# A four-layer kernel: key and value work, router products, dummy products and the last expert stage rearranged

## The chip, the cores and the metric

The kernel runs on one core of a Trainium2 chip, as one launch. A core has five engines with queues of their own, tied by semaphores: TensorE (PE; products, into PSUM), VectorE (DVE), ScalarE (ACT), GpSimd (POOL), and SyncE (SP), which here issues transfers. PSUM has eight banks of 512 fp32 columns. The metric is the device time of one execution in microseconds (us), as a median over runs; less is better.

## The reference, cut to what matters

Eight sublayers stand one after the other on `x` (8 batches of 128 tokens, 256 wide). Each adds `f(layernorm(x))` to `x`. All arithmetic here is fp32 unless said.

- Layer 0: retention-like attention with group norm; an FFN with emulated fp8.
- Layer 1: attention with 16 heads of 8 over a context; an FFN with a weight and rank-16 corrections from 2 of 8 experts.
- Layer 2: attention with 32 heads of 8 in which queries and keys are normalized per head:

```
q = x @ Wq.T;  k, v from context @ Wk.T, context @ Wv.T
q = q * rsqrt(mean(q*q) + 1e-6);  k likewise          # per head
out = softmax(q @ k.T * 8**-0.5) @ v
```

  and a mixture of experts: each token goes to 2 of 8 experts (width 640, weights from sigmoid scores), and all go through 2 shared ones.
- Layer 3: attention with clipped scores; a mixture as in layer 2 (width 176, softmax weights, a sigmoid share on the shared part):

```
topk_w, topk_i = top_k(router(x), 2);  weights normalized to sum 1
out = sum_e weight_e * (silu(x Wg_e) * (x Wu_e)) Wd_e + share * shared(x)
```

## The kernel before, in words

Each sublayer is a function with one block; in it every engine has its own list of instructions, in an order written out by hand. A block ends with a barrier of all engines. `keep_busy(bank, n)` (line 1102) issues n dummy products of 128x128 whose result is not used.

*Layer-1 attention* (`l1_attention`). Scores are computed in 64 steps of 4 heads; a step is a score product set (line 861), an exponential on ScalarE (948) and products with the values (876), with denominators every second step (886). The maximum that a row subtracts comes from *probes* (839): score products whose maxima VectorE takes (981), which are turned, split in parts on GpSimd and written by SP into a row of the operand (`load_max`, line 742). Probes run ahead of the scores by a number of sets that `probed(n)` gives (line 705). Eight sets, each followed by two dummies, come before step 0. Keys and queries go through DRAM.

*Layer-1 FFN* (`l1_ffn`). 14 dummies, transposes of the normalized rows (`turn_xn`, 1112), copies on ScalarE (`copy_xnT`), low-rank and router products (1168), 22 dummies while VectorE routes (1024 to 1054) and weights the low-rank rows (1209), their transposes (1173), and output products (1181, 1182). SP loads the layer-2 attention's weights meanwhile (1152 to 1154).

*Layer-2 attention* (`l2_attention`). Key products of the context (1267), copies and squares on ScalarE; query products (1282); per head a sum of squares (1414), ln and exp on ScalarE (1372, 1374), and a Newton step on VectorE (1423 to 1429); keys scaled on GpSimd (1259), queries on VectorE (1434); transposes; value products (1293) copied into padded tiles by VectorE (1455); queries masked per head group (1398, 1463). Then 16 units of scores (1327), exponential (1404), products with values (1340).

*The mixtures* (`moe_ffn`, twice). Dummies, transposes, router products (1737) into bank 7, then the shared experts in 8 *pieces* of 256 tokens and one shared expert: `up(p, k)` (1750), silu on ScalarE (1931), gate times up on VectorE (`hidden`, 2059), `down(p)` (1764), addition to `x` (2069). Meanwhile VectorE picks two experts (1024 to 2003), TensorE ranks the tokens (`ranks`, 1773 and 1775), VectorE computes each token's slot (`slots`, 2024 to 2052), and GpSimd scatters the rows into slots in DRAM (1696, 1719). After `before` pieces come 23 tiles of 128 slots, each with one expert: rows turned (1787), gate and up (1798 or 1811), down (1845 or 1823), the result copied by ScalarE (1943) and stored. The remaining pieces follow. Layer 2 holds the weights as the stationary operand (`shape.held`: VectorE copies them, 2098) and has `before=5`; layer 3 is `by_token`, with `before=6`: its rows carry the number of their place, two row buffers, and GpSimd scatters each result to its token (1712). At the end SP loads the results (1670) and VectorE adds them, weighted (2087).

A last block stores `x` (2583).

What sets the order around the change: TensorE's written list; SP's list, in which a wait holds back all later transfers; and VectorE's list, where routing, slots and hidden products stand behind each other.

## Time and profile before

| | us |
|---|---|
| median of 3 runs | 937.58 (932.97, 937.58, 950.75) |
| the profiled execution | 939.82 |
| its span, first to last instruction | 938.0 |
| TensorE busy, products | 830.1 (88%) |
| VectorE busy | 499.0 (53%) |
| ScalarE busy | 299.8 (32%) |
| GpSimd busy | 215.5 (23%) |
| mean granted clock of TensorE | 0.953 of full |

Stages, by the first normalization of each: layer-1 attention from 137, its FFN from 313, layer-2 attention from 345, its FFN from 434, layer-3 attention from 718, its FFN from 801, the store from 932.

How to read it. Times in a trace are us from the start of the span. A *timeline* row has start, length, engine, line of the kernel, operation, output and input, shapes, count, and in brackets the idle time of the engine just before and what ended it. A row of *busy time by stretch* has from:to, length, busy us (and instructions) of PE, PEld (weight loads), DVE, ACT, POOL, then the granted clock, the busy share of the 16 transfer engines, and GB/s. A row of *groups by line* has line, engine, operation, shapes, count, busy us, mean ns of one, and idle time before. The clock of TensorE has two levels, 2.4 GHz (1.00) and 1.2 GHz (0.50). Products are pipelined, so a busy TensorE need not be at its peak.

### The profile page before, as it was taken

Reading aid. Unit: us, or ns where it says so; the run is one execution under the profiler, and the core shown is the slowest. Engines: PE = TensorE matmul, PEld = TensorE weight load, DVE = VectorE, ACT = ScalarE, POOL = GpSimd, SP = SyncE. Lnnn points to the kernel's source line nnn. Section 1 sums busy time; section 2 is a strip of 40 time slices with the busy share of each in tenths; the row PEclk is TensorE's granted clock in tenths of the full one; section 3 lists DMA queues with packets and bytes.
Section 4 is the critical chain, followed back from the end, with each engine's and each line's share of the span. In section 5 each row is a group of like instructions: output and inputs, shape, how many; then the busy total and the mean of one; then the engine's idle time right before and its main releaser. Section 6 shows DMA issues by size and latency. Waiting matters only on the chain. (4 is left out here: it accounts for less than half of the span.)

```text
span 938.0 us, 16909 instructions
## 1 busy us (share of the span) xinstructions
PE 830.1 (88%) x6685; PEld 639.8 (68%) x6685; DVE 499.0 (53%) x1059; ACT 299.8 (32%) x479; POOL 215.5 (23%) x232
## 2 busy tenths in 40 slices
PE   4886767999999789898999999999998887898995
PEld 3673365444444677566888999999986566786764
DVE  4896886558783459245413332333126599543324
ACT  3245712335556125652111121222113332112330
POOL 1000000348879202000140000000061100253550
PEclk9998898679999999998999999999999999799998
DMA  7803317224300100003991011110032000732324
GB/s 232 253 10 102 94 30 188 68 53 127 76 3 2 57 1 1 2 3 122 389 402 51 29 35 46 35 45 29 23 91 69 0 3 1 212 102 79 105 89 140
DMA packets 63984, 79.71 MB, mean 85 GB/s; under 512 B 8787, under 2 KB 57155, under 8 KB 62627
## 3 DMA queue, kind: packets, MB, share of 16 engines
q1 hardware_dynamic: 58995, 68.08, 23.3%
q0 software_dynamic: 3408, 9.32, 2.9%
q10 hardware_dynamic: 1504, 1.25, 0.4%
q8 instruction: 54, 0.88, 0.4%
q14 instruction: 23, 0.19, 0.1%
HBM read 54.61 MB, written 23.61 MB: 83 GB/s over the span
## 5 line engine op out<-in xcount | busy, mean ns | idle before, releaser
L1811 PE MATMUL PS<-XN,arena 128*128 128x128 f32 x920 | 106.5, 275 | 0.0
L1811 PEld LDWEIGHTS PS<-XN,arena 128*128 128x128 f32 x920 | 104.6, 192 | 0.1
L1750 PE MATMUL PS<-XNT,arena 128*128 128x256 f32 x448 | 104.1, 390 | 0.5 <-ACT arena L1943 0.5
L981 DVE TENSOR_REDUCE arena<-PS 128x2 f32<-128x512 f32 x128 | 82.0, 685 | 29.6 <-PE PS L839 29.0
L1750 PEld LDWEIGHTS PS<-XNT,arena 128*128 128x128 f32 x448 | 87.3, 196 | 13.2 <-ACT arena L1943 0.9
L948 ACT ACTIVATE arena<-PS 128x1024 f32<-128x1024 f32 x64 | 65.2, 1024 | 65.6 <-PE PS L861 60.8
L1102 PE MATMUL PS<-ident 128*128 128x128 f32 x546 | 72.0, 290 | 11.6 <-PEq L2578 10.9
L795 POOL TENSOR_TENSOR arena<-arena 128x1024 f32<-128x1024 f32 x32 | 75.1, 2354 | 29.8 <-PE PS L886 27.5
L1102 PEld LDWEIGHTS PS<-ident 128*128 128x128 f32 x546 | 69.3, 206 | 14.7 <-issue 13.0
L2059 DVE TENSOR_TENSOR arena<-CTX,PS 128x256 f32<-128x256 f32 x56 | 23.4, 421 | 96.8 <-ACT CTX L1931 96.7
L2124 DVE TENSOR_TENSOR XN<-CTX,PS 128x640 f32<-128x640 f32 x23 | 18.9, 822 | 102.2 <-ACT CTX L1956 102.2
L122 POOL TENSOR_TENSOR rstd<-vareps,minus_half 128x4 f32<-128x4 f32 x16 | 18.1, 1132 | 233.1 <-DVE vareps L109 233.1
L1726 POOL DMA_INDIRECT arena<-slot_results,arena x16 | 15.2, 949 | 200.3 <-DMA slot_results<-CTX 195.7
L839 PE MATMUL PS<-arena 73*128 73x256 bf16 x256 | 49.6, 304 | 10.2 <-DMA arena<-scr_q 5.1
L1931 ACT ACTIVATE CTX<-PS 128x256 f32<-128x256 f32 x56 | 21.4, 384 | 113.5 <-PE PS L1750 113.5
L1764 PE MATMUL PS<-arena 128*128 128x256 f32 x224 | 51.3, 380 | 2.8 <-DVE arena L2059 2.8
L1823 PE MATMUL PS<-arena,XN 128*128 x230 | 53.5, 379 | 0.0
L1764 PEld LDWEIGHTS PS<-arena 128*128 128x128 f32 x224 | 42.2, 190 | 9.6 <-DVE arena L2059 4.0
L1823 PEld LDWEIGHTS PS<-arena,XN 128*128 128x128 f32 x230 | 42.0, 190 | 4.8
L876 PE MATMUL PS<-arena 128*32 128x256 f32 x512 | 44.4, 421 | 0.1
L1956 ACT ACTIVATE CTX<-PS 128x640 f32<-128x640 f32 x23 | 16.2, 704 | 88.4 <-PE PS L1811 88.4
L861 PE MATMUL PS<-arena 76*128 76x256 bf16 x256 | 42.9, 295 | 1.2 <-DMA arena<-arena 1.2
(312 smaller groups left out, 1380.4 us busy)
## 6 DMA issues: line engine op xcount, KB each, us to landing
arena<-in_l2f_gate_up SPq DMA_DIRECT2D x10, 1280.0 KB
arena<-in_l2f_down SPq DMA_DIRECT2D x10, 640.0 KB
scr_k<-arena SPq DMA_DIRECT2D x24, 192.0 KB, 2.5
arena<-scr_k SPq DMA_DIRECT2D x8, 576.0 KB
arena<-scr_q SPq DMA_DIRECT2D x24, 192.0 KB
arena<-in_l3f_gate_up SPq DMA_DIRECT2D x10, 352.0 KB
named_rows<-arena SPq DMA_DIRECT2D x1, 2955.5 KB, 27.5
arena<-named_rows SPq DMA_DIRECT2D x23, 128.5 KB, 2.1
```

The costliest lines, as they stand in the source:

```text
L795: nc.gpsimd.tensor_tensor(ES[:, q % 2, :, :], E[:, first, :, :], E[:, first + 1, :, :], ALU.add).then_inc(sum_ready, 1)
L839: t = nc.tensor.matmul(PS[:, n % 2, tc * POS:(tc + 1) * POS], QS[b % BUFS][0:MAX_ROW, k, tc * P:(tc + 1) * P], KS[b % BUFS][0:MAX_ROW, k, ...
L861: t = nc.tensor.matmul(PS[:, 2 + 2 * (n % 2) + j // 2, (j % 2) * POS:(j % 2 + 1) * POS], KS[b % BUFS][0:STACK_ALL, h, c * P:(c + 1) * P], ...
L876: t = nc.tensor.matmul(PS[32 * j:32 * j + 32, 6 + b % 2, 0:POS], VZ[b * PC + c][:, g * P + 32 * j:g * P + 32 * j + 32], E[:, n % 4, j, :], ...
L948: nc.scalar.activation(E[:, n % 4, :, :].rearrange("p (a b) t -> p a (b t)", a=2), PS[:, 2 + 2 * (n % 2):4 + 2 * (n % 2), :], ACT.Exp, sca ...
L981: nc.vector.tensor_reduce(MX[:, b, PC * k:PC * k + PC], PS[:, (RING * (2 * b + k // HH) + k % HH) % 2, :].rearrange("p (c s) -> p c s", c=PC),
L1102: nc.tensor.matmul(T.PS[:, bank, 0:P], T.ident[:, :], T.ident[:, :], start=True, stop=True)
L1750: t = nc.tensor.matmul(PS[:, up_bank(n), half * QUARTER:(half + 1) * QUARTER], WSGU[p // 4][:, c, half * cols + starts[k]:half * cols + st ...
L1764: t = nc.tensor.matmul(PS[:, down_bank(p), b * D:(b + 1) * D], HT[p % 2][:, k, b * S:(b + 1) * S], WSD[p // 4][:, k, :], start=(k == 0), s ...
L1811: i = nc.tensor.matmul(HELD_GU[t % 2][:, j * P:(j + 1) * P], HELD[t % 2][j // chunks][:, c, j % chunks * P:(j % chunks + 1) * P], ROWST[:, ...
L1823: i = nc.tensor.matmul(PS[:, y_bank(t), 0:D], GHT[:, t % 2, k, :], WD[:, bass.ds(expert[t], 1), k, :], start=(k == 0), stop=(k == chunks - 1))
L2059: nc.vector.tensor_tensor(HT[p % 2][:, k, :], SILU[:, n % 2, :], PS[:, up_bank(n), QUARTER:2 * QUARTER], ALU.mult).then_inc(h_ready, 1)
```

## The change

- Layer-1 attention: 40 instead of 20 dummies before the probes, 6 more before step 0, and two behind each probe set of steps 0 to 4. `probed` gives its four extra sets in steps 1 to 4 instead of 4, 8, 12 and 16. The layer-2 weights are loaded here, behind batch 6's loads.
- Layer-1 FFN: the layer-2 key and value products, the squares and sums, the scaled keys (GpSimd) and the value tiles (now ScalarE) are made here, in place of the 36 dummies. A class `L2Keys` holds the shared parts.
- Layer-2 attention: starts from scaled keys; query work in halves; 6, 18 and 8 dummies; the second half's query transposes and masks stand behind score unit 1.
- Mixtures: one dummy behind each of the first eight transposes and five after all; VectorE copies half of the turned rows; a router product pair set behind each of the first eight product pairs of `up(0, 0)` and `up(0, 1)`; up products wait for their own weights alone. In layer 2 the first two hidden products stand inside the choice of experts.
- Layer-3 mixture: `before=7`; ranks and `down(0)` after piece 1's up products; other PSUM banks (`up` in three, `down` in two); four row buffers; each row also carries its weight, which ScalarE applies as it copies the result; a buffer is reloaded once its result is copied; results gathered in one transfer per two batches, added unweighted; each two batches stored by SP as soon as they are final, inside the block.

```diff
-        return min(PROBE_STEPS, n + 1 + STEPS_H + 4 + min(n // 4, 4)) if n >= 0 else STEPS_H + 4
+        return min(PROBE_STEPS, n + 1 + STEPS_H + 4 + min(n, 4)) if n >= 0 else STEPS_H + 4
...
+                if b == B - 2:
+                    sp.dma_start(T.l2_wkv, T.dram["l2_wkv"].rearrange("(c p) o -> p c o", c=DC)).then_inc(T.l2_w_in, 16)
...
-            keep_busy(nc, T, 0, 20)
+            keep_busy(nc, T, 0, 40)
             pe.wait_ge(const_in, 32)
...
+            keep_busy(nc, T, 6, 6)
             for n in range(B * STEPS_B):
                 scores(n // STEPS_B, n % STEPS_B)
                 for m in range(probed(n - 1), probed(n)):
                     probes(m)
+                    if n <= 4:
+                        keep_busy(nc, T, 7, 2)
...
+            if c == 0 and busy_bank is not None:
+                keep_busy(nc, T, busy_bank, 1)
...
 def l1_ffn(nc, T, sem):
...
-            keep_busy(nc, T, 7, 14)
...
+            keys(0)
+            keys(1)
+            keys(2)
             turn_xn(nc, pe, T, xn_ready, xn_turned)
+            keys(3)
...
-            keep_busy(nc, T, 3, 22)
+            for p in range(4):
+                values(p)
             for b in range(B):
                 pe.wait_ge(t_ready, b + 1)
+                if b % 4 == 0:
+                    pe.wait_ge(v_ready, 4 * (b // 4 + 1))
...
+            value_tiles(0)
             act.wait_ge(gap_ready, 1)
             nc.scalar.activation(R.gap, R.gap, ACT.Exp).then_inc(exp_ready, 1)
+            for p in range(1, 4):
+                value_tiles(p)
             for k in range(2):
                 act.wait_ge(t_turned, k + 1)
...
 def l2_attention(nc, T, sem):
...
+            turn_heads(KN, 0, 0, k_turned)
+            turn_heads(KN, 0, 1, k_turned)
+            keep_busy(nc, T, 7, 6)
...
+            turn_x(0)
+            queries(0)
+            turn_x(1)
+            queries(1)
+            pe.wait_ge(kT_ready, 2 * DC)
+            keep_busy(nc, T, 0, 18)
             pe.wait_ge(q_ready, 4)
             turn_heads(QN, 4, 0, q_turned)
+            keep_busy(nc, T, 0, 8)
...
                 scores(n)
+                if n == 1:
+                    pe.wait_ge(q_ready, 8)
+                    turn_heads(QN, 4, 1, q_turned)
...
                 nc.scalar.activation(E[:, n % SLOTS].rearrange("p j g n -> p j (g n)"), PS[:, 0:4, :], ACT.Exp, scale=SCALE).then_inc(exp_ready, 1)
+                if n == 1:
+                    masked_queries(1)
...
 def moe_ffn(nc, T, sem, name, shape, d_gate_up, d_down, d_router):
...
-                if t >= 2:
-                    sp.wait_ge(rows_turned, t - 1)
+                if t >= n_rows:
+                    sp.wait_ge(rows_turned, t - n_rows + 1)
                 if shape.by_token:
...
+                        sp.wait_ge(y_ready, t - n_rows + 1)
...
+            for g in range(B // 2):
+                sp.wait_ge(final_ready, g + 1)
+                sp.dma_start(T.out[2 * g:2 * g + 2].rearrange("b p d -> p b d"), X[:, 2 * g:2 * g + 2, :]).then_inc(T.out_stored, 16)
...
-            turn_xn(nc, pe, T, xn_ready, xn_turned, source=XROWS)
+            turn_xn(nc, pe, T, xn_ready, xn_turned, source=XROWS, busy_bank=7)
+            keep_busy(nc, T, 7, 5)
...
+                        if p == 0 and k < 2:
+                            route((4 * k + 2 * half + c))
                 t.then_inc(up_mm, 1)
...
-                        if k == 0 and p > first:
+                        if k == 0 and p > first and p != 1:
                             down(p - 1)
-                    if p == shape.slots_after:
+                    if p == 1:
                         ranks()
+                        down(0)
...
-            pe.wait_ge(x_done, 2 * before)
+            if not shape.by_token:
+                pe.wait_ge(x_done, 2 * before)
...
+                if shape.by_token:
+                    nc.scalar.activation(Y[t % n_y], PS[:, y_bank(t), 0:D], ACT.Copy, scale=LOADED[:, t % n_rows, D + 1:D + 2]).then_inc(y_ready, 1)
+                    return
...
+            if shape.held:
+                hidden(0, 0)
...
+            def routed_pair(g):
+                dve.wait_ge(gathered[g], 16)
+                pair = slice(2 * g, 2 * g + 2)
+                steps.mark(nc.vector.tensor_tensor(X[:, pair, :], X[:, pair, :], PAIRED[:, pair, 0, :], ALU.add))
+                steps.settle()
+                nc.vector.tensor_tensor(X[:, pair, :], X[:, pair, :], PAIRED[:, pair, 1, :], ALU.add).then_inc(final_ready, 1)
...
-    moe_ffn(nc, T, sem, "l3f", MoeShape(L3_SI // L3_I, L3_I, False, before=6, slots_after=0, by_token=True),
+    moe_ffn(nc, T, sem, "l3f", MoeShape(L3_SI // L3_I, L3_I, False, before=7, slots_after=0, by_token=True),
...
-                for b in range(0, B, 2):
-                    sp.dma_start(out[b:b + 2].rearrange("b p d -> p b d"), T.X[:, b:b + 2, :]).then_inc(stored, 16)
-                sp.wait_ge(stored, 16 * (B // 2))
```

## Rows read from the trace of the kernel before

**Rows 1.** Busy time by stretch: three of layer-1 attention, one of the end.

```profile
150.00:160.00 10.00, 4.89 (x25) 4.03 (x24) 3.32 (x6) 0.00 (x0) 0.00 (x0) 0.66 0.83 220
170.00:200.00 30.00, 29.23 (x169) 12.07 (x168) 15.28 (x25) 9.71 (x12) 12.63 (x13) 0.50 0.20 47
210.00:312.00 102.00, 94.55 (x1034) 48.37 (x1034) 69.97 (x120) 57.11 (x68) 83.94 (x75) 1.00 0.19 48
917.40:924.20 6.80, 5.87 (x28) 4.83 (x27) 2.42 (x7) 0.77 (x2) 0.00 (x0) 1.00 0.98 301
```

**Rows 2.** Timeline of TensorE, layer-1 attention: first probes, first scores.

```profile
155.22 1.01 PE L839 MATMUL PS<-arena 73*128 73x256 bf16 x4 [5.11 <-DMA arena<-scr_q]
168.27 0.60 PE L861 MATMUL PS<-arena 76*128 76x256 bf16 x4 [1.17 <-DMA arena<-arena]
```

**Rows 3.** Timeline of ScalarE, layer-1 exponentials: steps 0, 10, 24 and 32.

```profile
168.91 1.02 ACT L948 ACTIVATE arena<-PS 128x1024 f32<-128x1024 f32 x1 [6.03 <-PE PS L861]
201.00 1.02 ACT L948 ACTIVATE arena<-PS 128x1024 f32<-128x1024 f32 x1 [2.66 <-PE PS L861]
231.42 1.02 ACT L948 ACTIVATE arena<-PS 128x1024 f32<-128x1024 f32 x1 [0.30 <-PE PS L861]
247.46 1.02 ACT L948 ACTIVATE arena<-PS 128x1024 f32<-128x1024 f32 x1 [0.30 <-PE PS L861]
```

**Rows 4.** Groups by line: the head maxima of VectorE.

```profile
L981 DVE TENSOR_REDUCE arena<-PS 128x2 f32<-128x512 f32 x128 | 82.0, 685 | 29.6 <-PE PS L839 29.0
```

**Rows 5.** Timeline of TensorE, dummy products (L1102, two instructions each), two stages.

```profile
325.40 5.07 PE L1102 MATMUL PS<-ident 128*128 128x128 f32 x44
434.26 6.06 PE L1102 MATMUL PS<-ident 128*128 128x128 f32 x28 [1.61 <-PEq L2578]
```

**Rows 6.** Timeline of TensorE, layer-1 FFN: low products, then first output products.

```profile
321.62 3.94 PE L1168 MATMUL PS<-arena,XNT 128*128 128x136 f32 x32 [0.88 <-ACT XNT L1121]
333.18 1.13 PE L1181 MATMUL PS<-arena,XNT 128*128 128x256 f32 x4
```

**Rows 7.** Timeline of layer-2 attention up to its first scores.

```profile
345.57 7.14 PE L1267 MATMUL PS<-arena,CTXT 128*128 128x256 f32 x32 [1.76 <-PEq L2578]
349.75 2.51 DVE L113 TENSOR_SCALAR XN<-X,mv,rstd 128x256 f32<-128x256 f32 x7
365.16 0.33 ACT L1372 ACTIVATE arena<-arena 128x128 f32<-128x128 f32 x1
367.28 1.42 DVE L1434 TENSOR_TENSOR arena<-PS,arena 128x256 f32<-128x256 f32 x4
369.54 2.42 ACT L1398 ACTIVATE arena<-PS,arena 128x512 f32<-128x512 f32 x4 [3.71 <-PE PS L1301]
374.55 1.14 PE L1327 MATMUL PS<-arena 32*128 32x512 f32 x8 [0.28 <-DVE arena L1455]
```

**Rows 8.** Timeline of the layer-2 FFN: router products, first up products, chosen experts.

```profile
443.00 3.74 PE L1737 MATMUL PS<-arena,XNT 128*128 128x8 f32 x32 [0.79 <-ACT XNT L1121]
446.59 10.57 PE L1750 MATMUL PS<-XNT,arena 128*128 128x256 f32 x40
451.39 0.23 DVE L2003 TENSOR_TENSOR arena<-arena 128x64 f32<-128x64 f32 x1
```

**Rows 9.** Timeline of TensorE, layer-3 FFN: router, first up products, first row tile.

```profile
809.78 5.02 PE L1737 MATMUL PS<-arena,XNT 128*128 128x9 f32 x32 [0.79 <-ACT XNT L1121]
814.65 5.74 PE L1750 MATMUL PS<-XNT,arena 128*128 128x256 f32 x16
852.24 0.44 PE L1787 MATMUL PS<-ident,arena 128*128 128x128 f32 x2 [0.97 <-DVE X L2069]
```

**Rows 10.** Timeline of the end: last result copy, routed results, output stores.

```profile
912.66 0.38 ACT L1943 ACTIVATE arena<-PS 128x256 f32<-128x256 f32 x1 [1.72 <-PE PS L1845]
923.71 7.30 DVE L2087 SCALAR_TENSOR_TENSOR X<-arena,X 128x256 f32<-128x256 f32 x16
933.15 1.96 SPq L2583 DMA_DIRECT2D out_x<-X  x4
```

More of the change, by code:

```diff
@@ L1210, in _ @@
                                         over_last(CW[:, b, :], RANK), ALU.mult).then_inc(t_ready, 1)
+            for h in range(2):
+                L2K.mean_squares(nc, dve, 0, h, k_squared, sums, ms_ready, 0)
+            for h in range(2):
+                L2K.newton(nc, dve, steps, 0, h, h, root_ready).then_inc(krms_ready, 1)
             for k in range(4):
@@ L1911, in _ @@
             down_tile(SLOT_TILES - 1)
-            pe.wait_ge(y_ready, SLOT_TILES)
+            if not shape.by_token:
+                pe.wait_ge(y_ready, SLOT_TILES)
             shared_pieces(before, pieces)
@@ L1997, in _ @@
             steps.settle()
-            top_two(nc, steps, R)
+            first_max(nc, steps, R.scores, R.top[:, 0, :], R.onehot[:, 0], R.tie, R.priority)
+            steps.mark(nc.vector.scalar_tensor_tensor(out=R.scores, in0=R.onehot[:, 0], scalar=-1e30, in1=R.scores,
+                                                      op0=ALU.mult, op1=ALU.add))
+            if shape.held:
+                hidden(0, 0)
+            steps.settle()
+            first_max(nc, steps, R.scores, R.top[:, 1, :], R.onehot[:, 1], R.tie, R.priority)
+            if shape.held:
+                hidden(0, 1)
             steps.mark(nc.vector.memset(CHOSEN[:, B, :], 0.0))
@@ L2074, in shared_pieces @@
                     for k in range(chunks):
-                        hidden(p, k)
+                        if p or k >= 2 or not shape.held:
+                            hidden(p, k)
                         if k == 1 and p > first:
@@ L2135, in _ @@
             dve.wait_ge(x_done, 2 * (pieces - 1))
+            if shape.by_token:
+                for g in range(B // 2 - 1):
+                    routed_pair(g)
+                add(pieces - 1)
+                dve.wait_ge(x_done, 2 * pieces)
+                routed_pair(B // 2 - 1)
+                return
             routed_results()
```

356 lines of the change are left out of this document (186 added, 170 removed).

## The prediction

> **What bounds the kernel now.** I read the page first, for the busy shares: TensorE leads with 88%, no other engine passes 53%. Then the busy time by stretch, for the clock; then the timelines of the stages that the diff touches; last the chain of waits, which ends in TensorE work and, after the last expert tile, in VectorE's additions. Four places hold time that is not work at full speed.
>
> (a) Layer-1 attention. Over 30 us TensorE is busy 29.23 and its clock stands at 0.50, that is 1.2 GHz; later it holds 1.00 (2.4 GHz) for 102 us [rows 1]. Steps 0 to 10 take 32.1 us, 3.21 a step; steps 24 to 32 take 16.04, 2.0 a step [rows 3]. Before the drop TensorE waited twice for a transfer, 5.11 and 1.17 us [rows 2]; the stretch with the first wait shows a mean clock of 0.66.
> (b) Layer-2 attention spends 29.0 us from its first product to its first scores [rows 7].
> (c) In both expert FFNs the router products, which stream 8 or 9 columns, run alone; the clock is halved right behind: 16 up products take 5.74 us, where 32 of that shape take 7.14 [rows 7, 9], and 40 take 10.57 instead of 8.9 [rows 8].
> (d) At the end 7.30 us of additions and a store behind a barrier follow the last product [rows 10].
>
> **The change, part by part.** All is reckoned against the profiled execution, 939.82 us (span 938.0), 0.2% above the median of the runs, 937.58. A minus is a gain.
>
> *Layer-1 attention, -11.5.* If the clock is full from step 0 on, 24 steps that took 62.5 us take 24 x 2.005 = 48.1: -14.4 [rows 3]. Added: 20 dummies at 44/2 = 22 in 5.07 us, 0.23 each [rows 5], so 4.6 us inside the 5.11 us wait: nothing, and at most 4.6 if the transfer came earlier. Six dummies, 1.4 us, inside the 1.17 us wait: 0.2. The first probes run at full clock; what that saves is between 0 (the max-row transfer still lands when it did) and 1.3; I take 0.6. Steps 1 to 4 now carry two sets of probes and four dummies. From below VectorE bounds them: four maxima of 0.685 [rows 4] are 2.74 us against 2.0, 2.9 us over four steps. From above TensorE: 94.55/102 of 2.0 [rows 1], plus one set at 0.5 (half of 1.01 at half clock [rows 2]), plus 0.92 of dummies is 3.3, 5.1 over four steps. I take 3.3, near the lower end, because the busy row counts overlapping products twice; step 0 adds little. The sets are taken from steps 4, 8, 12 and 16, whose load is in the 2.0. The three layer-2 weight loads that SP now issues here stand ahead of the last two max-row loads; those are wanted eight steps, 16 us, after they can be issued, which hides them; without that cover a step, 2 us, would be at stake. Bounds of the term: -14.4 and -8; without full clock see the rivals.
>
> *Layer-1 FFN, +2.2.* Three sets of key products (24 of the 32 in 7.14 us [rows 7], 5.4 us) stand where 14 dummies (3.2) stood; the transposes behind them end with the normalized rows anyway. The fourth set, 1.8, lies beside ScalarE's copies and moves the low products by some 0.8, to end at 326.4 instead of 325.56 [rows 6]. Then 32 value products (7.1) replace 22 dummies (5.07) while VectorE routes; they end at 333.5. ScalarE must take four value tiles of the last pair before it copies the turned tiles; each costs at most the 0.38 of a 128x256 copy [rows 10] and I take 0.3. So the output products start about 335.4 instead of 333.18 [rows 6]. The key sums on VectorE and the key scaling on GpSimd lie beside those products, about 10 us; both feed only the next stage. Bounds: 0 and +4.
>
> *Layer-2 attention, -5.0.* Gone from the front: key and value products, their copies, squares and tiles. The first half of the normalized rows is there at about 350.9 (the second at 352.26 [rows 7]); transposed and copied, query products run 352.3 to 355.9 (half of 7.14), transposes and copies to 357.6, the second half to 361.2. The squares of the first half now stand on ScalarE behind all four copies, so from 357.6; Ln to scaled queries took 365.16 to 368.70, 3.5 us [rows 7], so these are ready near 363.1. TensorE is then still in 18 dummies (4.1 us) to 365.3; what is late next is the dummies themselves. Eight transposes (1.0) and four masks (2.42) give the first scores at 368.6 instead of 374.55: -6.0. The second half's masks, 2.42, now stand between exponentials 1 and 2; 1.4 of it lies beside products: +1.0. Bounds: -6 and, with the clock halved in the sparse start or a chain 3 us longer, -1.
>
> *Layer-2 FFN, +1.2.* The 14 leading dummies run at half clock, 6.06 us [rows 5], so the normalized rows are already waiting; 13 more at 0.23 are 3.0 on the path, less the 0.79 idle now [rows 8]: the router starts 2.1 to 2.2 later. Mixing costs no product; the 1.7 us of halved clock goes. But the logits come after all the first 16 up products, 5.7 us later, and the experts are chosen 4.9 us after them (446.74 to 451.62 [rows 8]), now with two hidden products of 0.4 between: 458.1, where the rank products began at 457.16. Behind them wait the first down products and then the scatter, which has 25 us of pieces as cover. Bounds: -2 and +3.
>
> *Layer-3 FFN, -4.5.* Half clock costs 1.3 on the router and 2.2 on 16 up products [rows 8, 9]. Here normalized rows pace the transposes, so the dummies between cost nothing and the five behind cost 0.4. Router and first up products end near 817.5, logits 2.7 later; four up products are done at 821.1, with the ranks due at 821.3. From there against the old order: one down product more (1.75), 0.9 later, two down products that wait, by my reckoning, 1.7 together for hidden pieces standing behind the slot computation on VectorE, and the wait of 0.97 for the additions ahead of the first row tile [rows 9] gone. So the tiles begin at about 855.6 instead of 852.24, the row loads being there by about 853.5 since GpSimd's scatter moves only 1.5. The tile loop is TensorE's and keeps its 60.4 us; the weight that ScalarE now applies rides on the copy. The last result copy comes at 916.0. One piece, not two, remains, beside the scatter and gather. The gather ended 11.5 after that copy (912.66 to 924.2 [rows 1, 10]): 927.5. Additions of the last piece and the last pair (at 7.30/16 a row block) end at 930.1; the first three pairs lie beside the gather. The last store started at most 3.4 before the end of the span; here too, and without the barrier ahead: 933.5 against 938.0. Bounds: -8 and -1.
>
> The gather moves 2 MB at 301 GB/s with the transfer engines 0.98 busy [rows 1]; I use that. The Trainium skill (Perfetto Trace Analysis, Engine Utilization) puts the memory's peak at 358 GB/s; by it the gather would be an estimated 1.1 us shorter and the total as much lower. No row here reaches that for this transfer.
>
> Sum: -11.5 + 2.2 - 5.0 + 1.2 - 4.5 = -17.6, so 922.
>
> **The rivals.** Two per cent, about what a measurement of this kernel can tell from no change, lies at 918.8 and 956.3.
>
> R1, the clock still falls and the dummies bring it back within some four steps, as it came back after the first probes: 4 x 1.2 and 18 dummies partly at half clock, +7: 929. Chance 0.10.
>
> R2, the other side: the clock falls at step 0 and stays. Dummies at 0.43 [rows 5] then add 18 x 0.43 = 7.8 us to an engine that has none free (29.23 of 30 [rows 1]). With h steps at half clock the stage changes by 1.2 (h - 10) + 7.8 - 2.3 (the steps 10 to 24 that took 30.4 instead of 28.1 [rows 3]); the other stages give -6.1. Ten steps give 939; from eleven on the kernel is slower than before, from 25 on by over 2%. For it: in those 30 us full work at half clock did not raise it. Against: 102 us in which it never fell. Chance 0.12, 0.04 beyond 2%. The Trainium skill (TensorE: Matmul & The Clock Gate, Part 1) says that the gate's observation runs free of the kernel's start, so the same kernel shows different numbers of slow products from run to run; by that rule R1 and R2 could alternate with the forecast between runs. No run here shows it.
>
> R3, a larger gain: layer-2 FFN begins at full clock, its 14 leading dummies take 3.2 instead of 6.06, rows pace the transposes as in layer 3, and its term becomes -2; the masks hide too: 918. Chance 0.24.
>
> R4, mixing does not do what it says: with the router set among the up products the clock still halves behind them; 1.7 in layer 2, 3 in layer 3: 927. Chance 0.10.
>
> **How the numbers follow.** Forecast 0.44, own range 917 to 928; a quarter of it and three quarters of R3, with a little beyond, lie under 918.8: faster 0.32. Slower 0.05 from R2. The range 912 to 939 reaches from R3's lower bounds to R2 at ten steps.
>
> **What would show it.** Clock 1.00 in the 30 us after the first scores, and step 24 about 50 us after step 0, not 62.5; output products of layer-1 FFN some 2 us later after their stage's start; first scores of layer-2 attention 23 us after its start; no halved clock behind the routers; first row tile 54.5 us after the layer-3 FFN's start, instead of 51.2; the gather, not additions, ending last before the final pair. Wrong would be a clock of 0.5 in layer-1 attention, tiles that wait for row loads (each now waits for the result four tiles back), or scores of layer 2 that wait for masks.

## The result, and the profile after

| | before | changed |
|---|---|---|
| median of 20 runs, us | 943.52 (932.97 to 950.75) | 932.57 (926.18 to 951.78) |
| the profiled execution, us | 939.82 | 926.18 |
| its span; mean clock | 938.0; 0.953 | 924.4; 0.972 |

The ratio is 0.9887, 95% interval 0.9865 to 0.9909: a gain of 1.1%, or 10.7 us, where the forecast of 922 stands for 2.3% of this median. Ratios here leave out executions more than 1.5% above the fastest of their kernel: two of the twenty before and three of the twenty changed. The profiled executions lie 3.7 us below the median before and 6.4 below it changed, where it is the fastest of the twenty. They differ by 13.6 us, and stage by stage (from first normalization to first normalization) they put it here:

| stage | before | changed | measured | forecast |
|---|---|---|---|---|
| layer-0 FFN (not touched) | 71.5 | 73.8 | +2.3 | 0 |
| layer-1 attention | 175.5 | 168.5 | -7.0 | -11.5 |
| layer-1 FFN | 32.8 | 34.6 | +1.8 | +2.2 |
| layer-2 attention | 88.7 | 81.5 | -7.2 | -5.0 |
| layer-2 FFN | 283.5 | 283.4 | -0.1 | +1.2 |
| layer-3 FFN and store | 137.0 | 133.7 | -3.3 | -4.5 |

**Layer-1 attention.** Busy time by stretch of the changed kernel (columns as in [rows 1]):

```profile
155.00:165.00 10.00, 8.28 (x65) 6.24 (x64) 7.23 (x13) 0.31 (x1) 1.11 (x3) 1.00 0.91 248
...
170.00:175.00 5.00, 3.70 (x21) 2.87 (x22) 1.68 (x4) 1.81 (x3) 1.11 (x3) 0.75 0.00 0
175.00:180.00 5.00, 4.28 (x32) 3.19 (x31) 4.33 (x8) 1.75 (x3) 2.34 (x1) 0.91 0.44 108
180.00:300.00 120.00, 113.58 (x1242) 57.67 (x1241) 84.78 (x145) 68.63 (x81) 94.88 (x85) 1.00 0.25 63
```

The clock still falls at the first steps, but for a few us, not for 30 as in [rows 1]. The timeline of TensorE has what goes before and what comes after: the first probes (from here in line 843), the scores of step 0 (865), and behind the scores of step 2 a transpose of maxima and the next probe.

```profile
156.98 0.60 PE L843 MATMUL PS<-arena 73*128 73x256 bf16 x4 [0.39 <-DMA arena<-scr_q]
...
171.15 0.60 PE L865 MATMUL PS<-arena 76*128 76x256 bf16 x4 [2.26 <-DMA arena<-arena]
...
179.06 0.28 PE L851 MATMUL PS<-ident,arena 128*16 128x128 f32 x1 [0.57 <-DVE arena L988]
...
179.71 0.39 PE L843 MATMUL PS<-arena 73*128 73x256 bf16 x2 [0.15 <-DVE arena L997]
```

The 40 dummies do fill the wait that took 5.11 us, 0.39 is left; but the wait at step 0 has grown from 1.17 to 2.26 us [rows 2]. The exponentials of steps 0, 5 and 24, against [rows 3]:

```profile
171.78 1.02 ACT L955 ACTIVATE arena<-PS 128x1024 f32<-128x1024 f32 x1 [8.47 <-PE PS L865]
...
189.45 1.02 ACT L955 ACTIVATE arena<-PS 128x1024 f32<-128x1024 f32 x1 [1.70 <-PE PS L865]
...
226.44 1.02 ACT L955 ACTIVATE arena<-PS 128x1024 f32<-128x1024 f32 x1 [0.30 <-PE PS L865]
```

Steps 0 to 24 take 54.66 us; before it was 62.51, and the forecast said about 50 (its own sum, 48.1 + 3.3, gives 51.4). The excess is at the front: steps 0 to 5 take 17.67, and the 19 behind them 36.99, 1.95 each. VectorE in those steps, maxima of step 2's second set, of both sets of step 3, and of step 4's first set:

```profile
179.59 1.29 DVE L988 TENSOR_REDUCE arena<-PS 128x2 f32<-128x512 f32 x2
181.91 2.48 DVE L988 TENSOR_REDUCE arena<-PS 128x2 f32<-128x512 f32 x4 [1.03 <-PE PS L843]
185.47 1.29 DVE L988 TENSOR_REDUCE arena<-PS 128x2 f32<-128x512 f32 x2 [1.07 <-PE PS L843]
```

VectorE, which was to be the bound, idles 1.03 us ahead of step 3's maxima and 1.07 ahead of step 4's for the next probe, and TensorE in turn waits 0.57 and 0.15 for VectorE: they take turns.

**Layer-1 FFN and layer-2 attention.** First output products of layer-1 FFN (against line 1181 in [rows 6]), then the first and the third score unit of layer-2 attention (against line 1327 in [rows 7]):

```profile
329.47 1.13 PE L1271 MATMUL PS<-arena,XNT 128*128 128x256 f32 x4 [0.49 <-ACT arena L1308]
```

```profile
365.19 1.14 PE L1424 MATMUL PS<-arena 32*128 32x512 f32 x8 [0.29 <-ACT arena L1486]
...
372.40 1.14 PE L1424 MATMUL PS<-arena 32*128 32x512 f32 x8
```

The output products start 21.65 us after their stage instead of 20.39. The first scores come 22.8 us after the start of the stage (342.38): the forecast was 23, before it was 29.0. From first to third unit it takes 7.2 us, before 8.2 (374.55 to 382.78).

**The mixtures.** Layer-2 dummies, first up product, the up products behind the router and the ranks (against [rows 8]); then the same of layer 3 from the up products on, with the first down products (1840) and the first row tile (1863) (against [rows 9]):

```profile
423.90 4.99 PE L1109 MATMUL PS<-ident 128*128 128x128 f32 x28 [1.55 <-PEq L2690]
...
433.76 0.67 PE L1820 MATMUL PS<-XNT,arena 128*128 128x256 f32 x2 [0.21 <-DMA arena<-in_l2f_gate_up]
...
440.77 5.67 PE L1820 MATMUL PS<-XNT,arena 128*128 128x256 f32 x24
446.40 0.44 PE L1849 MATMUL PS<-arena 128*128 128x72 f32 x2
```

```profile
807.02 3.70 PE L1820 MATMUL PS<-XNT,arena 128*128 128x256 f32 x16
...
813.99 3.64 PE L1840 MATMUL PS<-arena 128*128 128x256 f32 x8 [0.81 <-DVE arena L2073]
...
846.38 0.38 PE L1863 MATMUL PS<-ident,arena 128*128 128x128 f32 x2
```

24 up products take 5.67 us in layer 2 and 16 take 3.70 in layer 3: full clock behind the mixed routers. The ranks of layer 2 start 22.5 us after the stage, before 22.7. In layer 3 the halved clock has moved, to behind the ranks: eight down products take 3.64 us where later sets of the same shape take 1.90. The first tile starts 55.7 us after the stage (790.71); forecast 54.5, before 51.2. At the end, the last copy of a result, the first and last additions of gathered rows, and the stores (against [rows 10]):

```profile
906.60 0.48 ACT L2025 ACTIVATE arena<-PS,arena 128x256 f32<-128x256 f32 x1 [1.62 <-PE PS L1923]
```

```profile
914.47 0.69 DVE L2181 TENSOR_TENSOR X<-X,arena 128x512 f32<-128x512 f32 x1 [3.58 <-DMA arena<-token_results]
...
920.36 0.69 DVE L2183 TENSOR_TENSOR X<-X,arena 128x512 f32<-128x512 f32 x1
```

```profile
915.91 5.54 SPq L1735 DMA_DIRECT2D out_x<-X  x4
```

VectorE adds without a gap from 914.47 on, and its last addition ends 3.4 us before the span. From last copy to end it takes 17.8 us, before 25.3.

### The profile page after: what moved, and what is told of

Same layout as the page of the kernel before. It is cut to its first block and busy times, and to the rows that moved or that the text cites. A ratio compares the mean times of both kernels' runs of the same rounds, so it can differ in the third digit from the quotient of the medians.

```text
span 924.4 us, 17153 instructions
## 1 busy us (share of the span) xinstructions
PE 828.3 (90%) x6817; PEld 651.6 (70%) x6817; DVE 496.2 (54%) x1040; ACT 304.8 (33%) x492; POOL 215.9 (23%) x234
## 5 line engine op out<-in xcount | busy, mean ns | idle before, releaser
L1109 PE MATMUL PS<-ident 128*128 128x128 f32 x678 | 92.5, 292 | 9.9 <-PEq L2690 9.2
L1109 PEld LDWEIGHTS PS<-ident 128*128 128x128 f32 x678 | 88.4, 207 | 13.0 <-issue 11.2
L1820 PEld LDWEIGHTS PS<-XNT,arena 128*128 128x128 f32 x448 | 83.8, 191 | 11.3 <-DVE arena L2073 0.4
L843 PE MATMUL PS<-arena 73*128 73x256 bf16 x256 | 44.1, 276 | 5.2 <-DVE arena L997 2.3
L865 PE MATMUL PS<-arena 76*128 76x256 bf16 x256 | 39.5, 277 | 2.3 <-DMA arena<-arena 2.3
L880 PE MATMUL PS<-arena 128*32 128x256 f32 x512 | 40.9, 391 | 0.1
```

The costliest lines, as they stand in the source:

```text
L843: t = nc.tensor.matmul(PS[:, n % 2, tc * POS:(tc + 1) * POS], QS[b % BUFS][0:MAX_ROW, k, tc * P:(tc + 1) * P], KS[b % BUFS][0:MAX_ROW, k, ...
L865: t = nc.tensor.matmul(PS[:, 2 + 2 * (n % 2) + j // 2, (j % 2) * POS:(j % 2 + 1) * POS], KS[b % BUFS][0:STACK_ALL, h, c * P:(c + 1) * P], ...
L880: t = nc.tensor.matmul(PS[32 * j:32 * j + 32, 6 + b % 2, 0:POS], VZ[b * PC + c][:, g * P + 32 * j:g * P + 32 * j + 32], E[:, n % 4, j, :], ...
L1109: nc.tensor.matmul(T.PS[:, bank, 0:P], T.ident[:, :], T.ident[:, :], start=True, stop=True)
L1820: t = nc.tensor.matmul(PS[:, up_bank(n), half * QUARTER:(half + 1) * QUARTER], WSGU[p // 4][:, c, half * cols + starts[k]:half * cols + st ...
```

## The experiments

Fourteen runs of thirteen kernels, each timed beside the kernel before; every ratio is to that. "The list" is TensorE's list of layer-1 attention.

**Which part is worth what.** In *without_attention_1* the list is as before:

```diff
+        return min(PROBE_STEPS, n + 1 + STEPS_H + 4 + min(n // 4, 4)) if n >= 0 else STEPS_H + 4
...
+            keep_busy(nc, T, 0, 20)
...
-            keep_busy(nc, T, 6, 6)
...
-                    if n <= 4:
-                        keep_busy(nc, T, 7, 2)
```

> The changed kernel with the product list of layer-1 attention as before (20 dummies, none before step 0, none in the steps, extra sets in steps 4, 8, 12, 16). Theory 1 (the stage is worth what the two profiles show, 175.5 against 168.5 us): 7 us slower than the changed kernel, about 940 us or 0.996 of the kernel before, with a clock of 0.50 for some 30 us behind step 0. Rival (the clock is lost or kept by chance from run to run, whatever the dummies): the same time as the changed kernel, 0.988.

Measured: 935.16, ratio 0.9948 (0.9906 to 0.9990), so the list is worth about 0.6%, 5.7 us. The rival falls: its 0.988 lies outside the interval. In this profile the clock stood at 0.50 for some 17 us, not 30, and the stage took 171.4 us, not 175.5: the same list as before, another length of the drop.

In *without_layer_2_attention* the functions `l1_ffn` and `l2_attention` are those of before, less the three weight loads:

```diff
+            keep_busy(nc, T, 7, 14)
...
-            keys(0)
-            keys(1)
-            keys(2)
             turn_xn(nc, pe, T, xn_ready, xn_turned)
-            keys(3)
...
+            keep_busy(nc, T, 3, 22)
-            for p in range(4):
-                values(p)
```

> The changed kernel with layer-1 FFN and layer-2 attention as before (key and value products, squares and tiles in layer-2 attention again; the weights still load in layer-1 attention). Theory 1 (the stages add up: +1.8 and -7.2 in the two profiles): 5.4 us slower than the changed kernel, 938 or 0.994 of the kernel before. Rival (1.7 us of the 7.2 were a dip of the clock that the kernel before had only in its profiled run): 3.7 slower, 0.992, and no dip in the profile here.

Measured: 936.73, ratio 0.9951 (0.9907 to 0.9994), 0.6% or 6.0 us. Both stages are to 0.1 us as before, 32.8 and 88.7, the dip with them; scores and values (1346) of the first units on TensorE:

```profile
370.94 1.44 PE L1333 MATMUL PS<-arena 32*128 32x512 f32 x8 [2.51 <-ACT arena L1410]
372.31 3.27 PE L1346 MATMUL PS<-arena 128*32 128x128 f32 x64
...
376.59 1.96 PE L1346 MATMUL PS<-arena 128*32 128x128 f32 x64
```

64 value products take 3.27 us, the next 64 take 1.96. So the rival falls: the dip is there in both profiles of the old order. But the new order is not free of it. Of the fourteen profiles with it, nine have the full clock here, and the stage takes 81.5 to 81.8 us. In five the clock falls behind the first scores, and the stage takes 83.1 in four and 85.8 in one. One of the five is that of *sets_in_the_wait* (below); first, second and third score unit:

```profile
364.11 1.14 PE L1421 MATMUL PS<-arena 32*128 32x512 f32 x8 [0.29 <-ACT arena L1483]
367.34 1.91 PE L1421 MATMUL PS<-arena 32*128 32x512 f32 x8 [2.09 <-ACT arena L1491]
...
372.95 1.14 PE L1421 MATMUL PS<-arena 32*128 32x512 f32 x8
```

There the second unit takes 1.91 us instead of 1.14, and it is 8.8 us from the first to the third instead of 7.2. The end of the dip is a gain in most profiles, not of the order in itself.

In *without_mixtures* the mixtures and the last store are as before:

```diff
-            turn_xn(nc, pe, T, xn_ready, xn_turned, source=XROWS, busy_bank=7)
-            keep_busy(nc, T, 7, 5)
+            turn_xn(nc, pe, T, xn_ready, xn_turned, source=XROWS)
...
-                        if p == 0 and k < 2:
-                            route((4 * k + 2 * half + c))
```

> The changed kernel with both mixtures and the last store as before. Theory 1 (the stages add up: -0.1 in layer 2, -3.3 in layer 3): 3.4 us slower than the changed kernel, 936 or 0.992 of the kernel before. Rival (what the mixing saves is lost again behind the ranks, where the four down products took 3.64 instead of 1.9 us): then layer 3 with its old order is as quick up to the tiles or quicker, first tile 51 us after the start of the stage, and only the tail, 7.5, is lost.

Measured: 934.20, ratio 0.9918 (0.9886 to 0.9949), 0.3% or 2.9 us. The first tile starts 53.6 us after the start of the stage, the rest takes 85.7 us; changed, 55.7 and 78.0. The gain of layer 3 is the tail, as forecast; up to the first tile the old order is 2.1 us quicker here, not the 4.5 that the rival's 51 us gives. The layer-2 mixture took 285.2 us in this profile, 283.4 changed and 283.5 before. The three parts add up to 14.6 us, the whole to 10.7; each has an interval of some 4 us to either side, which covers the difference.

**What the double sets do.** *spread_sets* puts them back to steps 4, 8, 12 and 16:

```diff
-        return min(PROBE_STEPS, n + 1 + STEPS_H + 4 + min(n, 4)) if n >= 0 else STEPS_H + 4
+        return min(PROBE_STEPS, n + 1 + STEPS_H + 4 + min(n // 4, 4)) if n >= 0 else STEPS_H + 4
```

> The changed kernel with the four extra probe sets of layer-1 attention in steps 4, 8, 12 and 16 again; the 46 dummies ahead and two dummies behind each set of steps 0 to 4 stay. Theory 1 (the double sets are the mis-sized term: steps 1 to 4 took 15.5 us where 8.0 is the later rate, since each set waits for VectorE's maxima of the one before): steps 1 to 4 take 9 to 10 us at full clock and the stage is 5 us shorter, 0.983 of the kernel before. Rival (the double sets are the work that brings the clock back after the wait at step 0): the clock stays at 0.50 for tens of us, steps at 3.2 to 3.6 us, and the kernel is 5 to 15 us slower than the changed one, 0.993 to 1.005.

Measured: 935.36, ratio 0.9913 (0.9874 to 0.9951). No gain, and no test of theory 1's size either, since the clock did not stay full. In the profile (943.56 us, 8 above the median) it was at 0.55 from 168 to 183 us and again at 0.51 from 213 to 250, and the stage took 188.4 us. *no_step_dummies* takes away the other thing that changed in those steps:

```diff
-                    if n <= 4:
-                        keep_busy(nc, T, 7, 2)
```

> The changed kernel without the dummies behind the probe sets of steps 0 to 4; sets and the 46 dummies ahead stay. Steps 0 to 5 took 17.7 us in two profiles of this list, whether the clock came back at 172 or at 176. Theory 1 (a chain between TensorE and VectorE: a set waits for the maxima of the one before, and what TensorE does behind the second set is added): the dummies behind the second set of a step go from the path, those between the sets lie in its wait, so 0.45 a step, 2 us in all; steps 0 to 5 take 15.7 if the clock comes back by 176, 0.986 of the kernel before. Rival (the dummies bring the clock back): it stays at 0.50 beyond 180, steps 0 to 5 take 19 us or more, and the kernel is as fast as the changed one or up to 5 us slower.

Measured: 934.59, ratio 0.9938 (0.9908 to 0.9968): the rival was right. The profiled execution took 946.09 us, 11.5 above the median. Busy time by stretch:

```profile
175.00:230.00 55.00, 52.38 (x303) 22.34 (x304) 29.00 (x48) 17.44 (x22) 21.89 (x22) 0.50 0.28 71
```

For 55 us TensorE is busy 52.38 and the clock stays at 0.50. The executions that the ratio counts have mean clocks of 0.959 to 0.967, and those of the changed kernel 0.965 to 0.976, so a longer drop is not only in the profile. Without dummies in the steps the clock comes back later, then; with them it mostly comes back early, as R1 of the prediction had it, but not always (*rank_dummies* below).

**Where the sets cost nothing.** *sets_in_the_wait* puts three of them ahead of step 0:

```diff
-        return min(PROBE_STEPS, n + 1 + STEPS_H + 4 + min(n, 4)) if n >= 0 else STEPS_H + 4
+        return min(PROBE_STEPS, n + 1 + STEPS_H + 4 + (4 if n >= 4 else 3))
...
-            keep_busy(nc, T, 6, 6)
...
-                    if n <= 4:
-                        keep_busy(nc, T, 7, 2)
```

> The changed kernel with three of the four extra probe sets (two dummies behind each, as behind the eight others) ahead of step 0, in the place of the 6 dummies and in the 2.3 us in which TensorE then waits for the row of maxima; the fourth in step 4; no dummies in the steps. Theory 1 (the extra sets cost 1.9 us each in a step that already has one, and nothing in a wait): step 0 starts at most 1 us later after the start of the stage than in the changed kernel (31.8), TensorE waits less than 1 us there, the clock stays at 1.00, steps 0 to 5 take 12 us instead of 17.7, and the kernel is 5 us faster than the changed one, 0.983 of the kernel before. Rival (the clock falls all the same, now with nothing to bring it back): 0.50 for 10 to 30 us from step 0, and no gain or a loss against the changed kernel, 0.988 to 1.0.

Measured: 931.76, ratio 0.9898 (0.9840 to 0.9956). TensorE no longer waits for the row at step 0, and that step starts 33.1 us after the stage instead of 32.5, as theory 1 had it. But the clock fell without that wait:

```profile
175.00:190.00 15.00, 13.79 (x82) 5.97 (x83) 7.97 (x14) 4.71 (x6) 7.56 (x10) 0.55 0.33 83
```

Steps 0 to 5 took 13.96 us, from step 2 on at half clock. So the clock also falls where there is no wait at step 0. *cover_the_wait* fills most of the wait in the changed kernel (0.59 us is left) and keeps all else:

```diff
-            keep_busy(nc, T, 6, 6)
+            keep_busy(nc, T, 6, 16)
```

> The changed kernel with 16 instead of 6 dummies ahead of step 0 of layer-1 attention, 2.3 us more, so that TensorE has work through the wait for the row of maxima. In every list run so far the clock fell to 0.50 within 8 us of step 0. Theory 1 (the wait is what halves it): 1.00 through steps 0 to 5, which take 16.2 us instead of 17.7 (17.7 and 19.1 us were measured with 3.4 and 6.8 us at half clock, so 0.42 us per us), and the kernel is 1 to 2 us faster than the changed one. Rival (the sparse first steps, where TensorE waits for VectorE's maxima several times, halve it): the clock falls all the same, a few us later, steps 0 to 5 stay at 17.5 us or more, and the time is the same or up to 1 us longer.

Measured: 930.98, ratio 0.9904 (0.9871 to 0.9936), as the changed kernel. For the clock theory 1 holds in this profile; the time is no shorter. The profile shows the price of the double sets by itself, since the clock is full all through:

```profile
170.00:175.00 5.00, 3.93 (x32) 2.90 (x31) 3.19 (x6) 2.24 (x3) 1.91 (x4) 1.00 0.00 0
...
180.00:190.00 10.00, 8.80 (x86) 5.72 (x84) 6.57 (x11) 3.45 (x5) 3.93 (x5) 1.00 0.26 58
```

```profile
171.34 1.02 ACT L955 ACTIVATE arena<-PS 128x1024 f32<-128x1024 f32 x1 [9.03 <-PE PS L865]
...
173.10 1.02 ACT L955 ACTIVATE arena<-PS 128x1024 f32<-128x1024 f32 x1 [0.55 <-PE PS L865]
175.99 1.02 ACT L955 ACTIVATE arena<-PS 128x1024 f32<-128x1024 f32 x1 [1.86 <-PE PS L865]
...
180.19 1.02 ACT L955 ACTIVATE arena<-PS 128x1024 f32<-128x1024 f32 x1 [1.70 <-PE PS L865]
183.75 1.02 ACT L955 ACTIVATE arena<-PS 128x1024 f32<-128x1024 f32 x1 [2.53 <-PE PS L865]
...
187.95 1.02 ACT L955 ACTIVATE arena<-PS 128x1024 f32<-128x1024 f32 x1 [1.70 <-PE PS L865]
```

Steps 0 to 5 take 16.61 us, steps 1 to 5 14.85 where 8.02 is the later rate: 6.8 us for four double sets with their dummies. Two of a step's four dummies lie where VectorE waits for the next probe, some 0.5 us a step. What the clock gave, 1.1, went into a later step 0, 34.0 us after the stage instead of 32.5.

**The mixing.** *router_alone* issues all router products first again:

```diff
+            for b in range(B):
+                route(b)
...
-                        if p == 0 and k < 2:
-                            route((4 * k + 2 * half + c))
```

> The changed kernel with the router products of both mixtures ahead of the first up products again, all other dummies kept. Theory 1 (the router's narrow products alone halve the clock): the up products behind them run at half clock for 3 to 6 us in both mixtures, +1.7 in layer 2 and +1.5 to 2.2 in layer 3, where the logits come 6 us earlier and the wait around the ranks goes; in all 2 us slower than the changed kernel, 0.990. Rival (the five dummies ahead of the router are what keeps the clock): it stays at 1.00 behind the router, and the kernel is as fast or 1 to 2 us faster, since the ranks wait for nothing in layer 3.

Measured: 929.16, ratio 0.9877 (0.9837 to 0.9918), no slower than mixed. Up products behind the routers of layer 2 and of layer 3:

```profile
442.71 8.88 PE L1823 MATMUL PS<-XNT,arena 128*128 128x256 f32 x40
```

```profile
808.48 8.84 PE L1823 MATMUL PS<-XNT,arena 128*128 128x256 f32 x32
```

In layer 2, 40 up products take 8.88 us; before, with the same router products and no dummies next to them, 10.57 [rows 8], and in the profile of *without_mixtures* the clock fell there too. In layer 2 the rival is right, in one profile. In layer 3, with the same dummies, 32 take 8.84 instead of the 7.14 of [rows 7], so theory 1 holds there; but the ranks are then due without a wait, and the first tile starts at 55.3 instead of 55.7. Mixing moved the half clock in layer 3 from the up products to the down products. *sets_and_rank_dummies* goes after that:

```diff
+                        keep_busy(nc, T, 6, 1)
                         ranks()
+                        keep_busy(nc, T, 6, 4)
```

> The kernel with three sets ahead of step 0, and besides in layer 3 one dummy ahead of the rank products and four behind them, in TensorE's waits of 0.28 and 0.81 us there. Theory 1 (these waits and the narrow rank products halve the clock for the four down products behind, 3.64 instead of 1.9 us): those take 1.9 us, the first row tile starts 54.0 us after the start of layer-3 FFN instead of 55.7, and the kernel is 1.7 us faster than with the sets alone, 0.981. Rival (the narrow rank products alone halve it): the down products stay at 3.6 us and the dummies add up to 0.3.

Measured: 927.93, ratio 0.9872 (0.9828 to 0.9916). The down products:

```profile
821.01 1.14 PE L1106 MATMUL PS<-ident 128*128 128x128 f32 x8
821.98 1.98 PE L1837 MATMUL PS<-arena 128*128 128x256 f32 x8
```

1.98 us, so theory 1 holds for them, and they take 2.0 at most in all five profiles of lists with these dummies. Without, the clock fell around them in seven profiles of eight; in that of *without_attention_1* they took 2.00 with the same waits. The first tile starts 54.7 us after the stage, 1.0 earlier of the 1.7 expected, and the ratio of 0.981 was not reached. *rank_dummies* has the same five in the changed kernel:

> The changed kernel with the one dummy ahead of and four behind the rank products of layer 3 alone, as in the kernel with both. There the four down products behind took 1.98 instead of 3.64 us. Theory 1: the same here, the first row tile 1.1 us earlier after the start of the stage than in the changed kernel, and the kernel 1 us faster, 0.986 to 0.988 of the kernel before. Rival (the gain is given back in the wait of 0.93 us before the last down product ahead of the tiles, or in row loads): no difference, 0.989.

Measured: 931.28, ratio 0.9898 (0.9861 to 0.9934): 1 us is not resolved by the times. The tile starts at 54.5, but the stage takes 134.0 us, changed 133.7: in this profile the gain is given back behind the first tile, as the rival has it. The profiled execution, 952.08 us, 20.8 above the median, spends its excess in layer-1 attention (step 0 at 175.1):

```profile
175.00:235.00 60.00, 59.80 (x338) 31.60 (x340) 29.47 (x49) 17.97 (x22) 21.89 (x22) 0.50 0.24 63
235.00:300.00 65.00, 61.31 (x660) 30.74 (x652) 51.41 (x88) 36.96 (x45) 52.37 (x49) 1.00 0.27 63
```

Same list as the changed kernel, double sets, dummies and all, and the clock stays at 0.50 for 60 us, the stage takes 192.1 us: R2 of the prediction.

**A list that keeps the clock.** *sets_and_dummies* has the three sets ahead of step 0, two dummies behind the one set of each early step, and the rank dummies:

```diff
-        return min(PROBE_STEPS, n + 1 + STEPS_H + 4 + min(n, 4)) if n >= 0 else STEPS_H + 4
+        return min(PROBE_STEPS, n + 1 + STEPS_H + 4 + (4 if n >= 4 else 3))
...
-            keep_busy(nc, T, 6, 6)
...
-                    if n <= 4:
+                    if n <= 8:
```

> Three extra probe sets ahead of step 0 and the fourth in step 4, two dummies behind the one set of each of steps 0 to 8, and the rank dummies of layer 3. Without dummies in the steps, lists with this spacing ran at half clock for 12 to 55 us from step 0 on. Theory 1 (dummies bring the clock back, and single sets cost 2 us a step): half clock for 3 to 6 us, steps 0 to 9 take 23 us at most (9 steps of 2.0, 9 times 0.45 for dummies, 1 to 2 for the clock) where the changed kernel took 25.7 (171.8 to 197.0 is 10 steps), and the kernel is 3 to 4 us faster than the changed one, 0.985. Rival (it is the double sets that bring it back): half clock for more than 10 us, and the kernel is as fast as the changed one or slower.

Measured: 926.39, ratio 0.9871 (0.9832 to 0.9910). Clock 1.00 from 137 us on through the stage, steps 0 to 9 in 21.0 us (25.2 in the changed kernel: the 25.7 above was read wrong). Theory 1 holds, and is too modest: the clock did not fall at all. Side by side on one chip, with the changed kernel and with dummies up to step 4 only (`n <= 4`):

> The changed kernel once more, beside the two below on one chip. Theory 1 (the clock falls in the wait of 2.3 us ahead of step 0 and comes back early in most executions, late in some): 930 us in most, with a mean clock of 0.965 to 0.977, and some executions at 940 to 952 with a clock below 0.96. Rival (the executions at 950 had nothing to do with this stage): the same share of them in the two lists below.

> Three sets ahead of step 0, dummies in steps 0 to 8, rank dummies, once more. Theory 1 (nothing to wait for at step 0, so the clock does not fall): all executions at 922 to 932 with a clock of 0.970 to 0.975, a median 4 us below the changed kernel's. Rival (its six executions were lucky): some executions at 940 or more.

> The same with dummies in steps 0 to 4 only. Theory 1 (a clock that has not fallen in the first five steps stays up): as fast or 1.8 us faster (four steps of 0.45), all executions below 932. Rival (the steps up to 8, where products with values have just set in, still need them): some executions with a clock below 0.965 and 935 us or more.

Measured: the changed kernel 930.31, ratio 0.9858 (0.9807 to 0.9909), one of six executions at 958.72 with a mean clock of 0.937; the sets with dummies to step 8 923.43, ratio 0.9801 (0.9753 to 0.9849); with dummies to step 4 922.89, ratio 0.9785 (0.9739 to 0.9830). All six executions of the last, 921.73 to 924.85, lie below all six of the changed kernel, from 926.75 on. So theory 1 holds in all three in the main (for the second it gave a median 4 us below the changed kernel's; it is 6.9), and the last list beats both kernels. These two lists also have the rank dummies. The last one's stretches, and its steps 0, 1, 5 and 24:

```profile
165.00:185.00 20.00, 17.85 (x165) 12.16 (x163) 15.02 (x27) 7.71 (x10) 9.26 (x12) 1.00 0.35 77
185.00:300.00 115.00, 107.29 (x1180) 55.03 (x1176) 79.03 (x136) 64.89 (x78) 93.20 (x82) 1.00 0.23 60
```

```profile
170.40 1.02 ACT L954 ACTIVATE arena<-PS 128x1024 f32<-128x1024 f32 x1 [9.00 <-PE PS L865]
...
171.73 1.02 ACT L954 ACTIVATE arena<-PS 128x1024 f32<-128x1024 f32 x1
...
182.13 1.02 ACT L954 ACTIVATE arena<-PS 128x1024 f32<-128x1024 f32 x1 [1.70 <-PE PS L865]
...
219.11 1.02 ACT L954 ACTIVATE arena<-PS 128x1024 f32<-128x1024 f32 x1 [0.30 <-PE PS L865]
```

Steps 0 to 24 take 48.71 us, and the stage 162.9, 12.6 less than before: what the forecast had wanted of the change, from another list. Its steps 1, 2 and 3, with one set and two dummies, take 2.20, 2.00 and 2.00 us; step 4, the one that is left with two sets, takes 4.20, as in *cover_the_wait*. Its layer-2 attention is the one that took 85.8 us.

## Why the prediction was right or wrong

**The step that failed** is in layer-1 attention: "I take 3.3, near the lower end, because the busy row counts overlapping products twice", with bounds of 2.9 and 5.1 us for two sets a step in steps 1 to 4. At full clock they cost 6.8 (*cover_the_wait*). Each bound summed one engine; but a set waits for the maxima of the one before in two PSUM banks, and VectorE waits for TensorE to come round again. A step is VectorE's four maxima (2.48 in the row above) plus its wait while TensorE does the rest (1.04 to 1.07 in that profile, and 0.40 in step 1, where no products with values stand yet), and every second step the transpose: 2.89, 4.20, 3.56 and 4.20 us. This working is read from the timeline; that a double step costs 4.20 in the list above too bears it out. 6.8 for 3.3 is 3.5 us of the 4.5 missing there.

**The condition failed too**: "If the clock is full from step 0 on". The clock fell in all six profiles with the changed list, worked out from their stretches: for some 3.4 us in two, 6.8 and 6.9 in two, 10 in one, with 17.7, 19.0 to 19.1 and 19.3 us for steps 0 to 5, and in the execution at 952 for 60 us. That is R1 (chance 0.10, 929 us) in most executions, and R2 (0.12) in a few, of which one was profiled. I had cited for this the Trainium skill (TensorE: Matmul & The Clock Gate, Part 1): the gate's observation is not tied to the kernel's start. By that rule the two alternate between runs of one kernel; the runs do alternate, with stages of 168.3 to 192.1 us from one list, but none shows that this is why. The same page of the Trainium skill has activity release the throttle; in the 60 us above TensorE was busy 59.80 and it was not released, so a busy engine in the trace was not enough here. Why the clock came back after 3 us in one execution and after 60 in another stays open.

**Step 0** came 0.9 later after the stage's start, where I had it 0.4 earlier. The maxima were turned 5.4 us after the first probe instead of 6.7, as I had the full clock give. But the row's transfer, 4.0 us from first issue to the scores before, took 6.5. The loads of batch 2 stand ahead of it on the queue, and it now comes 1.7 us behind their issue instead of 3.1; that this is the reason is read from the order, no run separates it. I had bounded that saving by zero from below; nothing excluded a loss. Against these, steps 5 to 24 took 1.1 less in all than at 2.005 each (some of them take 1.55; no run singles out why). Step 0 itself took 0.2 less. So -11.5 + 3.5 (double sets) + 1.1 (half clock) + 1.3 (start of step 0) - 1.1 (steps 5 to 24) - 0.2 (step 0) is -6.9; measured -7.0.

**Layer-1 FFN** was right (+1.8 for +2.2), if in part by luck: the output products came 1.3 later, not 2.2, and 0.5 was lost behind them. **Layer-2 attention**: the first scores were right to 0.2 us; the term missed 2.2, for I charged 1.0 for the masks between exponentials 1 and 2 and counted no end to the dip of the clock behind the first scores. The first three units take 1.0 less, not 1.0 more. In four of the five profiles of the new order that have the dip, they take 0.6 more than before and the stage gains 5.6, close to the -5.0. **Layer-2 FFN**: the dummies at the front took 4.99, not 6.06, and the first product mixed with the router's started 1.1 later, not 2.1, partway to R3. **Layer 3**: the tail was right in size (-7.5 for -7.8), with the last store at 3.4, but not in what sets it: from the first gathered pair on the additions, not the gather, run without a gap to the end. The tiles came 1.2 later than forecast, for the half clock behind the ranks, which I had put at nothing there. **Layer-0 FFN**, untouched, added 2.3 in the profiled execution; its clock falls between 85 and 115 us in both kernels, for different times, and in the changed one also between 66 and 75. Other profiles show 71.3 to 73.9.

So the median stands 10.6 above the forecast. 4.2 of it separate the profiled execution from the forecast, as in the table above; the other 6.4 separate that execution from the median, and the drops of the clock in layer-1 attention, longer than in it in four of the other five profiles with this list, are the part of it that the runs show. The base moved too: the forecast took the profiled execution before to lie 0.2% above its median, and it lies 3.7 us below that of twenty. The median lies inside the range and within 2% of the kernel before, which had the largest chance; but the range was held by R1 and R2, not by bounds on the term that failed.

## What to carry to other kernels

Where work is put two at a time into a loop in which two engines hand it back and forth through two buffers, add up the round trip, not each engine: it cost 6.8 us where sums by engine gave 2.9 to 5.1. Put such work into a wait that TensorE has anyway, ahead of the loop: three sets there delayed step 0 by 0.4 to 1.4 us, and with dummies kept in the steps, steps 0 to 24 took 48.7 to 50.5 us instead of 54.7, some 1 us of it the clock. A clock that is "kept" is a claim on every execution: time several, and look at the stage's clock in a long one before saying what a list does.

## What the runs showed of the hardware

A TensorE that the trace shows as busy can stay at half clock: 52.38 of 55 us and 59.80 of 60 us passed at 0.50. With dummies between the early steps and at most 0.6 us of wait at step 0 it stayed at 1.00 in all four profiles of such lists; with either alone it fell (dummies with waits of 1.7 to 3.0 us; no wait, but no dummies). In *router_alone*, with 13 dummies among and behind the transposes, layer 2's clock stayed full through and behind 32 router products of 8 columns in 3.7 us; in layer 3, with as many, it fell behind them. The gather at the end moved more than the 301 GB/s I used, ahead of the first store too (915.91):

```profile
912.00:914.00 2.00, 2.00 (x16) 1.89 (x15) 0.00 (x0) 0.00 (x0) 0.00 (x0) 1.00 0.93 299
914.00:916.00 2.00, 1.62 (x15) 1.43 (x13) 1.50 (x3) 0.00 (x0) 0.00 (x0) 1.00 1.09 367
```

The Trainium skill's 358 GB/s (Perfetto Trace Analysis, Engine Utilization), which I had weighed as a peak, is passed here by 367 (in a row whose busy share of 1.09, above one, calls for some caution); the same section of the Trainium skill adds that a core alone can pull more than that share. It bears on the end only through the first pair, for which VectorE waited 3.58 us; from there on the additions set it.
